# An attention block and a deformable convolution on one core: one of nine taps computed densely, eight gathered, samples in quarters of a tile

## The chip, the core and the metric

The kernel runs on one core of a Trainium2 chip. The metric is the device time of one execution in microseconds (us). A core has five engines with queues of their own: TensorE (PE; its weight loads are listed as PEld), VectorE (DVE), ScalarE (ACT), GpSimd (POOL) and SyncE (SP). They are ordered against each other by semaphores alone. TensorE writes to the accumulator memory PSUM, the other data lies in the on-chip memory SBUF or in HBM.

## The reference

Two layers run one after the other on x of shape 4 x 128 x 64 x 64.

```python
# layer 0: group norm, attention with 4 heads over 4096 positions, projection, skip
xn = group_norm(x)
q, k, v = split(einsum(xn, qkv_w) + qkv_b)
o = softmax(q @ k.T * hd**-0.5) @ v
x = einsum(o, proj_w) + proj_b + x
# layer 1: offsets from a 1x1 and a 3x3 convolution, then a modulated deformable convolution
offset_feat = conv1x1(concat([x, feat_s * 2]), W_off)
om = conv3x3(offset_feat, W_om) + b_om          # per group (8) and tap (9): dy, dx, mask
py, px = row - 1 + ky + dy, column - 1 + kx + dx
val = bilinear(feat_s, py, px) * sigmoid(mask)  # zero outside the image
out = relu(einsum(val, W_dcn) + b_dcn) + x
```

The feature map feat_s has the size of x here, so its resize is the identity. A bilinear sample is the sum over four neighbouring pixels, weighted by the distances; the same number is the sum over all pixels (Y, X) of relu(1 - |py - Y|) relu(1 - |px - X|) feat_s[Y, X].

## The kernel before

An image has 4096 positions. A step handles 512 queries (8 image rows), 8 steps an image, 32 steps in all, in loops that every engine walks by itself (`walk`). A tile is 128 positions; four tiles make a step, 128 the run. Tile t of step s is number 4s + t - 1, because the 3x3 convolution needs the row below: tile 0 of step s lies in the step before.

In a step, PE first computes all scores of the 512 queries in the layout that DVE needs for their maxima (64 pieces of 128 x 1024, line 466; `maxima` reduces each, line 641). `split_max` brings the maxima back as extra rows of the queries. Then come 32 key tiles of 128 keys: `scores` (lines 491 and 492) computes two pairs of heads, ACT takes the exponential of each pair (line 376), and `weigh` (lines 503 and 506) multiplies with the values and sums up. PE issues the scores of key tile kt + 1 ahead of the weighing of kt. Scores, maxima and small products share a ring of two PSUM slots of 128 x 1024 (`ring`): PE may fill a slot when its reader has counted up `ring_free`. Uses are numbered, and the number's parity is the slot.

Then DVE divides by the sums (line 663), PE projects, and the offset convolution (line 527) gives offsets and masks of the step. `points` turns them into indices and weights, a tile at a time.

POOL gathers: `gather` issues 72 indirect DMAs a tile (9 taps times 8 groups), each brings 64 numbers (4 neighbours times 16 channels) to each of 128 partitions (line 307), with three small additions on POOL after each two (line 304). One such addition a tile also takes the waits (line 282). The target `g` has two buffers of a whole tile. `sample_tile` on DVE weights the patches (line 744) and sums the four neighbours (line 747); PE transposes the nine taps in three rounds (line 538), ACT copies them, PE multiplies by the weights (line 543), ACT applies ReLU. Tile t of a step's four is sampled one step later: one behind the maxima, two inside the 32 key tiles, one at the end of the step. All engines but POOL take this work in the order written, so that a late gather holds up the attention behind it.

In the first four steps ACT also builds the tables of patches that are gathered from (`make_patches`).

Of the kernel before, what the change touches and what calls it, by code (L numbers as in the profile page):

```python
# [39 lines left out]
USES_ATT = USE_Q + USE_MAX + USE_M + USE_S + 1  # L40
# [5 lines left out]
assert USES_KV % 2 == 0 and USES_ATT % 2 == 0 and USES_OM % 2 == 0  # L46
# [3 lines left out]
DVE_KV, DVE_ATT, DVE_OM, DVE_POINTS, DVE_SAMPLE = 14, 9, 2, 11, 2  # L50


def build(nc, x, fs, fpad, wq, wk, wv, wproj, woff, wom, wdcn, cols, bv, bom, ident, grp,
# [7 lines left out]
    with ExitStack() as ctx:  # L61
# [56 lines left out]
        g = sb("g", [128, 2, SAMPLES, PATCH])  # L118
        val = sb("val", [128, SAMPLES * GC])
        vt = sb("vt", [128, TAPS, 128])  # L120
        rl = sb("rl", [128, 128])
        carrier = sb("carrier", [128, 2 + SAMPLES // RUN * RESTS])
# [4 lines left out]
        w4 = ps_x[1][:, 0:SAMPLES * 4]  # L127
# [14 lines left out]
        gathered = [sem(f"gathered{t}") for t in range(SUB)]  # L142
        val_ready = sem("val_ready")
        x_full, x_free = sem("x_full"), sem("x_free")
        relu_used, out_stored = sem("relu_used"), sem("out_stored")
        dve_kv, dve_att, dve_om, dve_points = sem("dve_kv"), sem("dve_att"), sem("dve_om"), sem("dve_points")
        dve_sample, dve_feats = sem("dve_sample"), sem("dve_feats")
# [11 lines left out]
        CUTS = (0, KT // 3, 2 * KT // 3, KT)  # L159

# [5 lines left out]
        def before_kv(b, k):  # L166
            return b * (USES_KV // 2 + STEPS_B * (USES_ATT // 2 + USES_OM // 2)) + k // 2

        def before_att(s, b, k):
            return s * (USES_ATT // 2 + USES_OM // 2) + b * (USES_KV // 2) + USES_KV // 2 + k // 2  # L170

        def before_om(s, b, k):
            atts = STEPS * (USES_ATT // 2) if isinstance(s, int) and s == STEPS else s * (USES_ATT // 2) + USES_ATT // 2
            return atts + b * (USES_KV // 2) + USES_KV // 2 + s * (USES_OM // 2) + k // 2
# [43 lines left out]
        def walk(eng, prepare, step):  # L218

            prepare(0)  # L220
            for s in range(4):
                step(s, 0)
            with eng.Fori(4, STEPS_B) as s:
                step(s, 0)
            with eng.Fori(1, B) as b:
                prepare(b)
                with eng.Fori(0, STEPS_B) as i:
                    step(b * STEPS_B + i, b)
            for s in range(STEPS, STEPS + 2):
                step(s, B - 1)  # L230

        @block.sync
        def _(sp):
# [19 lines left out]
            def step(s, b):  # L253
                attend, _, _, late, _ = does(s)
                if attend:
# [7 lines left out]
                    for dst, parts in zip((q1, q2), QPART_ROWS):  # L263
                        for r, part in enumerate(parts):
                            sp.dma_start(dst[r * HD:(r + 1) * HD, :, :],
                                         q_parts[part, :, :].rearrange("(h d) n -> d h n", d=HD)).then_inc(q_loaded, 16)
                if late:
# [4 lines left out]
            walk(sp, prepare, step)  # L272
# [3 lines left out]
        def _(pool):  # L276
# [15 lines left out]
            def gather(b, u, t):  # L292
                n = tile_number(u, t)
                pool.wait_ge(idx_ready[t], uses_of(u, t))
                if positive(n - 1):
                    pool.wait_ge(val_ready, n - 1)
                if positive(n):
                    pool.wait_ge(rested, n)
                carry_waits(n)
                for j in range(SAMPLES):  # L300
                    if j % RUN == 0:
                        for r in range(RESTS):
                            col = 2 + j // RUN * RESTS + r
                            last = nc.gpsimd.tensor_tensor(carrier[:, col:col + 1], carrier[:, 0:1], carrier[:, 0:1], ALU.add)  # L304
                        if j + RUN == SAMPLES:
                            last.then_inc(rested, 1)
                    nc.gpsimd.indirect_dma_start(  # L307
                        out=g[:, t % 2, j, :], out_offset=None, in_=patches[b],
                        in_offset=bass.IndirectOffsetOnAxis(ap=idx[:, t, j:j + 1], axis=0),
                    ).then_inc(gathered[t], 16)  # L310
# [559 lines left out]
```

## Time and profile before

| | |
|---|---|
| median of 3 runs | 13711.89 us (13710.2 to 13713.62) |
| the profiled execution | 13703.45 us |
| its span, first to last instruction | 13701.5 us |
| POOL busy | 81% |
| PE, DVE, ACT busy | 52%, 38%, 17% |
| mean granted clock of PE | 0.748 |

The span is what the profile's rows cover; about 2 us of the execution lie around it. Busy time is counted per engine; POOL's time between two gathers, listed as idle, is its own issue time. An engine's idle time is put down to what ended it.

### The profile page before, as it was taken

The numbers are of one execution on the slowest core, as the hardware profiler recorded it, in microseconds if no ns is written. First come the engines' busy times: TensorE is split into PE (matmuls) and PEld (weight loads), VectorE is DVE, ScalarE is ACT, GpSimd is POOL, SyncE is SP. The second block draws the span as 40 slices with busy tenths as digits, with TensorE's granted clock in tenths as the row PEclk, the third lists the DMA queues.
The fourth block names the chain that finished last, engine by engine and source line by source line (L and its number), as shares of the span: only waits on it lengthen the run. The fifth ranks groups of instructions, "written<-read, shape, count | busy, mean of one in ns | idle before, by whom it ended". The sixth has DMA issues, their size and how long they took to land.

```text
span 13701.5 us, 117708 instructions
## 1 busy us (share of the span) xinstructions
PE 7089.2 (52%) x35572; PEld 2756.8 (20%) x35572; DVE 5205.9 (38%) x5468; ACT 2384.1 (17%) x2845; POOL 11067.2 (81%) x23173
## 2 busy tenths in 40 slices
PE   5665555555554555455655455545465545545510
PEld 1222221212221211222212122212122112212100
DVE  3344444234443234442434442344442344432311
ACT  2221211211111211111211112111122111112100
POOL 0778888888888888888888888888888888888887
PEclk8887777777777777777877777777777777777755
DMA  3222111112111111112111111111211111111100
GB/s 94 83 78 64 46 29 29 29 30 56 29 28 29 26 28 29 29 29 55 33 28 29 28 29 29 26 28 29 62 29 29 24 29 29 29 29 26 27 24 22
DMA packets 474388, 494.36 MB, mean 36 GB/s; under 512 B 165808, under 2 KB 273712, under 8 KB 473648
## 3 DMA queue, kind: packets, MB, share of 16 engines
q0 software_dynamic: 294912, 302.58, 9.2%
q1 hardware_dynamic: 80816, 111.56, 3.0%
q10 hardware_dynamic: 97920, 71.35, 1.7%
q8 instruction: 343, 5.62, 0.2%
q14 instruction: 397, 3.25, 0.1%
HBM read 415.62 MB, written 69.21 MB: 35 GB/s over the span
## 4 chain that ended last, share of the span: by engine, by line
POOL 78%; issue 17%; DVE 2%; ACTq 1%; ACT 1%; PE 1%; DMA 1%; POOLq 0%; SPq 0%; DVEq 0%
POOL g L307 62%; POOL carrier L304 16%; DVE mx L641 2%; ACTq L344 1%; ACT p L376 0%; ACT patch_out L352 0%; PE ring L527 0%; DMA k_parts<-v 0%; POOL carrier L282 0%; DMA patches<-patch_out 0%; ACTq L355 0%; DVE val L747 0%; DVE g L744 0%; PE ps_x L543 0%; DMA q<-q_parts 0%
## 5 line engine op out<-in xcount | busy, mean ns | idle before, releaser
L307 POOL DMA_INDIRECT g<-patches,idx x9216 | 8786.0, 953 | 2105.7 <-issue 2051.7
L538 PE MATMUL ps_x<-ident_s,val 128*128 128x128 f32 x1152 | 284.7, 426 | 4444.1 <-DVE val L747 4442.3
L641 DVE TENSOR_REDUCE mx<-ring 128x1 f32<-128x1024 f32 x2048 | 2344.0, 1216 | 313.2 <-PE ring L466 313.2
L744 DVE TENSOR_TENSOR g<-g,ps_x 128x4608 f32<-128x4608 f32 x128 | 634.1, 4954 | 4734.3 <-DMA g<-patches,idx 4730.0
L376 ACT ACTIVATE p<-ring 128x1024 f32<-128x1024 f32 x2048 | 1989.8, 1021 | 2010.9 <-PE ring L492 1718.0
L304 POOL TENSOR_TENSOR carrier<-carrier 128x1 f32<-128x1 f32 x13824 | 2262.1, 200 | 87.9
L466 PE MATMUL ring<-k,q 128*128 128x512 bf16 x4096 | 1479.5, 451 | 1220.1 <-DVE mx L641 820.5
L491 PE MATMUL ring<-q,k 128*128 128x512 bf16 x4096 | 1610.4, 393 | 296.2 <-ACT p L376 228.6
L492 PE MATMUL ring<-q,k 67*128 67x512 bf16 x4096 | 1600.8, 391 | 0.0
L388 ACT COPY vt<-ps_x 128x512 f32<-128x512 f32 (+1 forms) x384 | 171.0, 481 | 7342.6 <-PE ps_x L538 7342.6
L538 PEld LDWEIGHTS ps_x<-ident_s,val 128*128 128x128 f32 x1152 | 219.7, 215 | 4554.1 <-issue 3792.0
L503 PE MATMUL ps_o<-p,v 128*32 128x512 f32 x8192 | 1115.4, 617 | 8.0 <-ACT p L376 8.0
L506 PE MATMUL ps_l<-p,ones_s 128*32 128x512 f32 x8192 | 1086.3, 603 | 0.0
L747 DVE TENSOR_REDUCE val<-g 128x1152 f32<-128x4608 f32 x128 | 1006.2, 7861 | 4.4
L663 DVE RECIPROCAL shared<-ps_l 128x512 f32<-128x512 f32 x32 | 107.4, 3358 | 1818.2 <-PE ps_l L506 1818.2
L466 PEld LDWEIGHTS ring<-k,q 128*128 128x128 bf16 x4096 | 247.2, 101 | 2483.8 <-DVE mx L641 2046.5
L491 PEld LDWEIGHTS ring<-q,k 128*128 128x128 bf16 x4096 | 407.1, 99 | 1538.8 <-issue 722.0
L527 PE MATMUL ring<-wom_s,win 128*128 128x216 f32 x2340 | 499.1, 381 | 110.5 <-DVE win L691 110.5
L543 PE MATMUL ps_x<-vt,wdcn_s 128*128 128x128 f32 x2304 | 511.1, 414 | 68.6 <-ACT vt L388 68.6
L527 PEld LDWEIGHTS ring<-wom_s,win 128*128 128x128 f32 x2340 | 480.3, 213 | 166.6 <-issue 139.4
L543 PEld LDWEIGHTS ps_x<-vt,wdcn_s 128*128 128x128 f32 x2304 | 478.2, 318 | 105.6 <-ACT vt L388 105.6
L492 PEld LDWEIGHTS ring<-q,k 67*128 67x128 bf16 x4096 | 410.3, 100 | 374.0 <-issue 39.3
(95 smaller groups left out, 2463.5 us busy)
## 6 DMA issues: line engine op xcount, KB each, us to landing
g<-patches,idx POOLq DMA_INDIRECT x9216
patch_in<-in_fpad ACTq DMA_DIRECT2D x544, 64.0 KB
patches<-patch_out ACTq DMA_DIRECT2D x136, 256.0 KB
k<-k_parts SPq DMA_DIRECT2D x96, 256.0 KB, 6.4
q<-q_parts SPq DMA_DIRECT2D x192, 128.0 KB, 3.1
k_parts<-v SPq DMA_DIRECT2D x16, 768.0 KB, 7.6
q_parts<-p SPq DMA_DIRECT2D x32, 384.0 KB, 2.6
p<-in_x SPq DMA_DIRECT2D x4, 2048.0 KB, 8.9
```

The costliest lines, as they stand in the source:

```text
L304: last = nc.gpsimd.tensor_tensor(carrier[:, col:col + 1], carrier[:, 0:1], carrier[:, 0:1], ALU.add)
L307: nc.gpsimd.indirect_dma_start(out=g[:, t % 2, j, :], out_offset=None, in_=patches[b], in_offset=bass.IndirectOffsetOnAxis(ap=idx[:, t, j: ...
L376: nc.scalar.activation(p[:, n % 4, :, :], ring[u % 2][:, :, :], ACT.Exp, scale=SCALE)\
L466: last = mm(ring[u % 2][:, i, :], q1[:, h, sub * 128:(sub + 1) * 128], k1[:, h, lo:lo + 512], start=True, stop=True)
L491: mm(ring[u % 2][:, i, :], k1[:, h, n], q1[:, h, :], start=True, stop=False)
L492: last = mm(ring[u % 2][:, i, :], k2[0:67, h, n], q2[:, h, :], start=False, stop=True)
L503: mm(ps_o[h * HD:(h + 1) * HD, :], v[:, kt, h * HD:(h + 1) * HD], p[:, (2 * kt + h // 2) % 4, h % 2, :], start=kt == 0, stop=kt == KT - 1)
L506: last = mm(ps_l[h * HD:(h + 1) * HD, :], ones_s[:, :], p[:, (2 * kt + h // 2) % 4, h % 2, :], start=kt == 0, stop=kt == KT - 1)
L527: last = mm(ring[k % 2][:, i, 0:OMC], lhs, wom_s[:, tap, :], start=tap == 0, stop=tap == TAPS - 1)
L543: last = mm(ps_x[1][:, 0:128], wdcn_s[:, tap, :], vt[:, tap, :], start=tap == 0, stop=tap == TAPS - 1)
L641: V.tensor_reduce(mx[:, n, c:c + 1], ring[u % 2][:, :, :], AX.XY, ALU.max).then_inc(ring_free[u % 2], 1)
L747: V.tensor_reduce(val[:, :].rearrange("p (j c) -> p j c", c=GC), g[:, t % 2, :, :].rearrange("p j (k c) -> p j c k", c=GC), AX.X, ALU.add)\
```

## The change

The ninth tap isn't gathered any more (DENSE = 1, PICKED = 8). For its 8 groups the sample is computed as a sum over the whole image. `distances` puts the tile's columns and rows into PSUM, ACT makes the hat functions relu(1 - |d|) of them (`make_hats`), 8 groups times 128 wide along X and 64 along Y. `columns_of_group` multiplies the X hats by the feature map (64 x 64 rows of 16 channels, two matmuls, one for each half of the image), which leaves 64 rows times 16 channels per position in a ring slot. `dense_group` on DVE multiplies them by the Y hats in the slot and sums over the rows; the mask follows for the 8 groups together. The feature map lies in SBUF (`fx`), and is loaded once an image by SP. There are 32 key tiles and 32 pairs of tile and group in a step, so each key tile takes one group, and its ring use stands between the two pairs of scores. The hats come ahead of every eighth key tile.

The eight gathered taps are handled in four parts of two taps. `g` has four buffers of a part (one tile together). Parts of three tiles are sampled at key tiles 1, 4, 7, ... 31, the rest at the end of the step and between the four quarters of the maxima. Weights of a part go to the same PSUM bank as its transposes, and the product with W_dcn is made part by part, one part later.

```diff
-        CUTS = (0, KT // 3, 2 * KT // 3, KT)
+DENSE = 1
+PICKED = TAPS - DENSE
+PARTS = 4
+EXP_PARTS = (1, 4, 7, 10, 13, 16, 19, 22, 25, 28, 31)
...
-        g = sb("g", [128, 2, SAMPLES, PATCH])
+        g = sb("g", [128, PARTS, 2 * GROUPS, PATCH])
...
+                if fresh:
...
+                        sp.dma_start(fx[i * WIDTH:(i + 1) * WIDTH, :, :],
+                                     fpad[bass.ds(b, 1), rows, :].rearrange("o (y x) c -> x (o y) c", x=PADW)[1:1 + WIDTH])\
+                            .then_inc(fx_loaded, 16)
...
             def gather(b, u, t):
                 n = tile_number(u, t)
...
-                if positive(n - 1):
-                    pool.wait_ge(val_ready, n - 1)
...
-                carry_waits(n)
-                for j in range(SAMPLES):
...
+                for part in range(PARTS):
...
+                    used = part_number(u, t, part) - PARTS + 1
+                    if positive(used):
+                        pool.wait_ge(val_ready, used)
+                    carry_waits(part_number(u, t, part))
+                    for j in range(CUTS[part] * GROUPS, CUTS[part + 1] * GROUPS):
...
+            def make_hats(s, b, t):
...
+                    nc.scalar.activation(wide, ring[k % 2][:, :, :].rearrange("p i n -> p (i n)"), ACT.Abs,
+                                         bias=plus_x, scale=-1.0).then_inc(ring_free[k % 2], 1)
...
+                    nc.scalar.activation(high, ring[k % 2][:, 0, :], ACT.Abs).then_inc(ring_free[k % 2], 1)
...
+                nc.scalar.activation(hats[:, :], hats[:, :], ACT.Relu, bias=ones_s[:, 0:1], scale=-1.0).then_inc(hats_ready, 1)
...
+            def distances(s, b, t):
...
+                    for j in range(GROUPS):
+                        at = d * GROUPS + j
+                        last = mm(ring[k % 2][:, j // 4, (j % 4) * 128:(j % 4 + 1) * 128],
+                                  dpos[:, t, 1, at:at + 1].to_broadcast([128, 128]), ident_s[:, :], start=True, stop=True)
...
+            def columns_of_group(s, b, t, j, d, fresh):
+
+                k = dense_use(s, t, j, d)
+                wait_slot_free(pe, before_att(s, b, k), k)
...
+                for i in range(2):
+                    rows = slice(i * WIDTH, (i + 1) * WIDTH)
+                    last = mm(ring[k % 2][:, i, :].rearrange("p (y c) -> p y c", c=GC), hx[rows, at:at + 128],
+                              fx[rows, :, j * GC:(j + 1) * GC], start=True, stop=True)
+                last.then_inc(ring_full, 1)
...
                 for pair in range(2):
...
+                    scores_of_pair(s, b, kt, pair)
+                    if dense and pair < DENSE:
+                        columns_of_group(s, b, t, j, pair, fresh)
...
+            def sample_part(s, t, part):
...
+                picked = g[:, part, 0:j1 - j0, :]
+                patch = picked.rearrange("p j (k c) -> p (j k) c", c=GC)
+                then(V.tensor_tensor(patch, patch, w4.unsqueeze(2).to_broadcast([128, (j1 - j0) * 4, GC]), ALU.mult))
...
+            def dense_group(s, b, t, j):
...
+                    cells = ring[k % 2][:, :, :].rearrange("p i (y c) -> p (i y) c", c=GC)
+                    then(V.tensor_tensor(cells, cells, hy[:, at * HEIGHT:(at + 1) * HEIGHT].unsqueeze(2).to_broadcast([128, HEIGHT, GC]),
+                                         ALU.mult))
+                    V.tensor_reduce(dval[:, t % 2, at * GC:(at + 1) * GC], cells.rearrange("p y c -> p c y"), AX.X, ALU.add)\
+                        .then_inc(ring_free[k % 2], 1)
...
+                    for kt in range(KT):
+                        if kt // KT_TILE in dense_tiles(s):
+                            dense_group(s, b, kt // KT_TILE, kt % KT_TILE)
+                        for t, part in parts_at(s, kt):
+                            sample_part(s - 1, t, part)
```

PE in the key loop before, the scores of one key tile and the weighing of the one ahead of it (L491 and L492 are the two halves of a score product, L503 and L506 the weighing, `ring_free0` and `ring_free1` the counts of the two slots):

```order
L491 MATMUL ring<-q,k 128x512 [waits ring_free1]
L492 MATMUL ring<-q,k 128x512
L491 MATMUL ring<-q,k 128x512
L492 MATMUL ring<-q,k 128x512
L491 MATMUL ring<-q,k 128x512 [waits ring_free0]
L492 MATMUL ring<-q,k 128x512
L491 MATMUL ring<-q,k 128x512
L492 MATMUL ring<-q,k 128x512
L503 MATMUL ps_o<-p,v 32x512 [waits ring_free0,ring_free1]
L503 MATMUL ps_o<-p,v 32x512 x3
L506 MATMUL ps_l<-p,ones_s 32x512 x4
```

The same place in the changed kernel (L607 and L608 are the scores, L641 the dense product, L663 the weighing):

```order
L607 MATMUL ring<-q,k 128x512 [waits ring_free0]
L608 MATMUL ring<-q,k 128x512
L607 MATMUL ring<-q,k 128x512
L608 MATMUL ring<-q,k 128x512
L641 MATMUL ring<-fx,hats 128x512 [waits ring_free1]
L641 MATMUL ring<-fx,hats 128x512
L257 REGISTER_ALU
L607 MATMUL ring<-q,k 128x512 [waits ring_free0]
L608 MATMUL ring<-q,k 128x512
L607 MATMUL ring<-q,k 128x512
L608 MATMUL ring<-q,k 128x512
L663 MATMUL ps_o<-p,v 32x512 [waits ring_free1]
```

Before, the two pairs of scores took one slot each. Now both take the same slot, the dense product the other, and the next key tile begins with the slot of the dense product.

DVE in the key loop before, between two sampled tiles of a step (L739 makes weights, L744 and L747 are the sampling, L755 adds a finished tile):

```order
L739 TENSOR_TENSOR ps_x<-lu 128x288 [waits x_free]
L205 ISA
L744 TENSOR_TENSOR g<-g,ps_x 128x4608 [waits gathered0,dve_sample]
L205 REGISTER_ALU
L747 TENSOR_REDUCE val<-g 128x1152 [waits x_full,dve_sample]
L752 REGISTER_ALU
L755 TENSOR_TENSOR feat_old<-feat_old,rl 128x128 [waits x_free]
```

DVE in the key loop of the changed kernel, at a key tile that also samples a part (L957 and L959 are the dense product's multiplication and sum, L931, L937 and L938 the part):

```order
L957 TENSOR_TENSOR ring<-ring,hats 128x1024 [waits ring_full]
L275 REGISTER_ALU
L959 TENSOR_REDUCE dval<-ring 128x16 [waits dve_dense]
L928 REGISTER_ALU
L931 TENSOR_TENSOR ps_x<-lu 128x64 [waits vt_ready]
L275 ISA
L934 REGISTER_ALU [waits dve_sample]
L937 TENSOR_TENSOR g<-g,ps_x 128x1024 [waits gathered0]
L275 REGISTER_ALU
L938 TENSOR_REDUCE val<-g 128x256 [waits dve_sample]
```

DVE's key loop held two tiles; now it holds 32 dense groups and 11 parts, and an instruction of a part that waits for its gather stands ahead of the next dense group.

## Rows read from the trace of the kernel before

**Rows 1.** The page: busy time by engine, and the chain that ended last:

```profile
PE 7089.2 (52%) x35572; PEld 2756.8 (20%) x35572; DVE 5205.9 (38%) x5468; ACT 2384.1 (17%) x2845; POOL 11067.2 (81%) x23173
...
POOL 78%; issue 17%; DVE 2%; ACTq 1%; ACT 1%; PE 1%; DMA 1%; POOLq 0%; SPq 0%; DVEq 0%
```

**Rows 2.** Groups by line: shapes, count | busy us, mean ns | idle before, releaser:

```profile
L641 DVE TENSOR_REDUCE mx<-ring 128x1 f32<-128x1024 f32 x2048 | 2344.0, 1216 | 313.2 <-PE ring L466 313.2
...
L747 DVE TENSOR_REDUCE val<-g 128x1152 f32<-128x4608 f32 x128 | 1006.2, 7861 | 4.4
L744 DVE TENSOR_TENSOR g<-g,ps_x 128x4608 f32<-128x4608 f32 x128 | 634.1, 4954 | 4734.3 <-DMA g<-patches,idx 4730.0
L543 PE MATMUL ps_x<-vt,wdcn_s 128*128 128x128 f32 x2304 | 511.1, 414 | 68.6 <-ACT vt L388 68.6
...
L517 PE MATMUL ring<-fs_s,woff_s 128*128 128x512 f32 x64 | 59.2, 1030 | 0.0
...
L626 DVE TENSOR_TENSOR v<-ring,bv_s 128x1024 f32<-128x1024 f32 x16 | 19.2, 1222 | 48.5 <-DMA k_parts<-v 33.4 <-PE ring L448 15.1
```

**Rows 3.** Timeline of POOL: start us, us, engine, line, operation [idle before]:

```profile
5076.01 0.95 POOL L307 DMA_INDIRECT g<-patches,idx  x1 [0.15 <-issue]
...
5078.87 0.95 POOL L307 DMA_INDIRECT g<-patches,idx  x1 [0.15 <-issue]
```

**Rows 4.** The one instruction per tile that takes POOL's waits: first and last start:

```profile
L282 POOL TENSOR_TENSOR carrier<-carrier x128: 192/201/291, 393.4 to 13574.1; 128x1 f32<-128x1 f32 x128
```

**Rows 5.** Timeline of DVE, one step in the middle of the run:

```profile
5136.91 3.36 DVE L663 RECIPROCAL shared<-ps_l 128x512 f32<-128x512 f32 x1 [47.46 <-PE ps_l L506]
...
5177.44 0.30 DVE L730 TENSOR_TENSOR lu<-lu,om 128x144 f32<-128x144 f32 x1
...
5193.22 0.25 DVE L714 TENSOR_SCALAR tmp<-base_s,steps_s 128x72 f32<-128x72 f32 x1
...
5217.51 73.49 DVE L641 TENSOR_REDUCE mx<-ring 128x1 f32<-128x1024 f32 x64 [9.72 <-PE ring L466]
...
5308.60 0.22 DVE L647 TENSOR_REDUCE nm<-mx 128x16 f32<-128x64 f32 x1
```

**Rows 6.** Timeline of PE, one key tile:

```profile
5002.52 0.39 PE L491 MATMUL ring<-q,k 128*128 128x512 bf16 x1
...
5004.37 1.07 PE L503 MATMUL ps_o<-p,v 128*32 128x512 f32 x8
...
5006.23 0.39 PE L491 MATMUL ring<-q,k 128*128 128x512 bf16 x1
```

**Rows 7.** Timeline of ACT in the same step:

```profile
5003.68 1.94 ACT L376 ACTIVATE p<-ring 128x1024 f32<-128x1024 f32 x2 [1.76 <-PE ring L492]
...
5316.71 1.02 ACT L376 ACTIVATE p<-ring 128x1024 f32<-128x1024 f32 x1 [4.61 <-PE ring L492]
```

**Rows 8.** Two stretches: us, busy time of each engine, granted clock, DMA:

```profile
5000.00:5031.00 31.00, 31.00 (x204) 9.37 (x206) 0.00 (x0) 16.88 (x18) 26.01 (x55) 1.00 0.10 24
5260.00:5291.00 31.00, 15.75 (x52) 2.95 (x52) 31.00 (x29) 0.00 (x0) 25.85 (x54) 1.00 0.10 24
```

**Rows 9.** Timeline of ACT in step 0, where tables of patches are made:

```profile
199.81 1.94 ACT L376 ACTIVATE p<-ring 128x1024 f32<-128x1024 f32 x2 [2.42 <-issue]
...
204.69 1.94 ACT L376 ACTIVATE p<-ring 128x1024 f32<-128x1024 f32 x2 [2.43 <-issue]
```

**Rows 10.** Timeline of DVE at the start and the end of the run:

```profile
21.89 4.84 DVE L596 BATCH_NORM_STATS2 bns<-p 128x6 f32<-128x512 f32 x8
...
94.17 0.55 DVE L632 TENSOR_SCALAR shared<-xs,gn 128x512 f32<-128x512 f32 x1 [2.68 <-DMA fs_s<-in_fs]
...
412.24 72.67 DVE L641 TENSOR_REDUCE mx<-ring 128x1 f32<-128x1024 f32 x64 [9.49 <-PE ring L466]
...
13678.53 4.96 DVE L744 TENSOR_TENSOR g<-g,ps_x 128x4608 f32<-128x4608 f32 x1 [82.17 <-DMA g<-patches,idx]
```

**Rows 11.** DMA issues: KB each, median us from issue to landing:

```profile
p<-in_x SPq DMA_DIRECT2D x4, 2048.0 KB, 8.9
```

More of the change, by code:

```diff
@@ new lines, in exps @@
+            def exps(s, b, kt):
+                if kt % KT_TILE == 0 and kt // KT_TILE in dense_tiles(s):
+                    make_hats(s, b, kt // KT_TILE)
+                for pair in range(2):
+                    u = score_use(s, kt, pair)
+                    n = 2 * kt + pair
+                    wait_slot_full(act, before_att(s, b, u), u)
+                    used = s * KT + (kt - 1)
+                    if positive(used):
+                        act.wait_ge(p_used, used)
+                    nc.scalar.activation(p[:, n % 4, :, :], ring[u % 2][:, :, :], ACT.Exp, scale=SCALE)\
+                        .then_inc(ring_free[u % 2], 1)
+                if isinstance(s, int) and s < B:
+                    for j in range(kt * TABLE_TILES // KT, (kt + 1) * TABLE_TILES // KT):
+                        make_patches(s, j)
@@ L396, in step @@
+            def step(s, b, fresh):
                 attend, offsets, sample, late, _ = does(s)
@@ L546, in step, with align @@
-            def step(s, b):
+            def align(n, part):
+                pe.wait_ge(vt_ready, n * PARTS + part + 1)
+                if part == 0 and positive(n):
+                    pe.wait_ge(relu_done, n)
+                taps = tuple(range(CUTS[part], TAPS if part == PARTS - 1 else CUTS[part + 1]))
+                for i, tap in enumerate(taps):
+                    last = mm(aligned, wdcn_s[:, tap, :], vt[:, i, :], start=tap == 0, stop=tap == TAPS - 1)
+                last.then_inc(vt_used, 1)
@@ L547, in step @@
+            def step(s, b, fresh):
                 attend, offsets, sample, late, _ = does(s)
@@ L781, in step @@
-                if late:
-                    add_tile(s - 2, 3)
-                if 0 in sample:
-                    add_tile(s - 1, 0)
-                if 1 in sample:
-                    sample_tile(s - 1, 1)
-                if attend:
+                    for sub in range(SUB):
+                        maxima(s, b, sub, sub + 1)
+                        if late:
+                            sample_part(s - 2, 3, sub)
+                    split_max(s, b, att)
+                    if (1 <= s) if isinstance(s, int) else True:
+                        points(s - 1, 3)
```

429 lines of the change are left out of this document (273 added, 156 removed).

## The prediction

> **What bounds the kernel now.** I read the page first. POOL is busy in 81% of the span, PE in 52%, DVE in 38%, and the chain that ended last is 78% POOL and 17% issue [rows 1]. So the gathers are to be followed. In POOL's timeline a pair of gathers with its three small additions returns every 5078.87 - 5076.01 = 2.86 us [rows 3]. A tile has 36 pairs, 103.0 us; the instruction that takes POOL's waits comes 128 times between 393.4 and 13574.1 us, which is 103.8 us a tile, so 0.8 us a tile is something else [rows 4]. 393 + 128 x 103.8 + some 25 at the end is the span: POOL never waits. DVE waits 4730 us for gathered data [rows 2]. That is 148 us in each of the 32 steps, but it isn't all free: PE runs key tiles while DVE waits. How much room a step has must come from its chain of work, once the gather is shorter.
>
> **What the change takes from POOL.** A tile keeps 32 pairs: 91.5 us, the 0.8, and 0.3 for three more waiting instructions, 92.6 us. 128 tiles are 11,853 us in place of 13,284. If nothing else moved the gain would be 1,430 us. A step of four tiles is then 370 us of POOL, and I work out what the rest of a step needs when no gather is waited for.
>
> **One key tile with dense work.** Now a key tile takes 5006.23 - 5002.52 = 3.71 us, half of it scores (1.85), half weighing [rows 6]; PE is busy all of the time at granted clock 1.00, which is 2.4 GHz [rows 8]. Afterwards the two ring slots carry three uses: scores of pair 0, the dense product, scores of pair 1. Pair 0 of the next key tile takes the slot which DVE has to empty of the dense product. So the loop goes round in: half the scores (0.93), the dense product, hand-off, DVE's multiplication, DVE's sum, hand-off. The hand-off is 5003.68 - (5002.52 + 0.93) = 0.23 us [rows 6, 7].
> The dense product is two f32 matmuls of 512 columns on different halves of the array's rows. No row shows that. Eight f32 instructions on four different column strips take 1.07 us [rows 6], two rounds of 0.53. An f32 matmul is two instructions: two halves side by side are two rounds, 1.07 us; one after another four, 2.1; and at 1.03 us an instruction, as at L517 [rows 2], 4.1. I take 1.07, since the strips of L503 do run side by side.
> DVE's multiplication of 128x1024 in PSUM by a repeated factor: 1.22 us as at L626, and L744 gives the same rate (4954 ns for 4608) [rows 2]. The sum reads cells that are 64 bytes apart. From below it is L641's 1.22 us for 1024 contiguous cells in PSUM; L747, which also steps 64 bytes, but in SBUF, takes 7861 ns for 4608, or 1.75 us for 1024 [rows 2]. I take 1.75, because the step is the same; 2.3 would be as much again above it.
> Together 0.93 + 1.07 + 0.23 + 1.22 + 1.75 + 0.23 = 5.43, with a small gap 5.46 us. PE's own work (1.85 + 1.85 + 1.07 = 4.8) and ACT's two exponentials (1.94) [rows 7] fit inside. 32 key tiles: 175 us, where they are 119 now.
> The Trainium skill (Advanced Engine Details and Errata, Memory Cachelines) says that an access which moves to a new line each time is slower, with lines of 16 bytes in SBUF and 8 in PSUM; L747 agrees, and by that rule the sum stays on the slow end, while without it the key tile would be 4.93 us.
>
> **Hats.** Four times a step the distances for a tile stand ahead of a key tile, and no dense product starts before the hats are made from them. PE: eight 128-column f32 products at 511.1 us / 1152 = 0.44 us (L543) [rows 2], 3.5 us; two of 512 columns, 2.1; then ACT's absolute value (0.55, half of an exponential) and ReLU on 1536 columns (1.5, at the exponential's rate), two hand-offs: 8.1 us, less the first scores that run beside it, 7.2. Four: 29 us.
>
> **Sampling in quarters.** A part costs DVE 0.2 + 1.22 + 1.75 = 3.2 us; sixteen cost what four tiles of 4.95 + 7.86 cost now. In the key loop DVE has room, but where a part is sampled its 3.2 us and the next dense product's 1.22 + 1.75 stand in one row behind each other, with hand-off 6.4 us in place of 5.46: 0.9 for each of 11 parts, 10 us. In the maxima nothing covers the four parts there: 13 us. The part behind the last key tile delays the end of the step by 3.2 us.
>
> **The step.** From the division by the sums (5136.91) to the second tile's points (5177.74) 40.8 us; the part, 3.3; points, next queries and the first maxima 5217.51 - 5193.22 = 24.3, the maxima 73.5 [rows 5]; four parts 13; from the last maxima to the first exponentials 5316.71 - 5308.60 = 8.1 [rows 5, 7]; the key loop 175 + 29 + 10; 3.2; small copies (positions, mask) 2.4. The sum is 383 us, over POOL's 370. So the bound passes from POOL to the ring between PE, ACT and DVE, and POOL gets 12 us of waiting a step.
> POOL's buffer is now four parts instead of two tiles. After the last part in the key loop POOL may go on for 4 x 23.15 us plus the part in the tail, 115 us; the part at the first quarter of the next maxima is used after 3.2 + 40.8 + 3.3 + 24.3 + 18.4 + 3.2 = 93. That holds, with 22 us to spare.
>
> **The whole.** Start: POOL begins at 393 as before. The first maxima of step 1 end at 412.24 + 72.67 = 485 [rows 10]. In steps 0 to 3 ACT also makes patches, 4.87 us a key tile (204.69 - 199.81) [rows 9]; of that 2.93 aren't exponentials, and exponential, hand-off, second scores, hand-off, exponential (0.97 + 0.23 + 0.93 + 0.23 + 0.97) with those 2.93 behind make a dense key tile of 6.3. Step 1: 485 + 8 + 8 x 4.87 + 24 x 6.3 + three hats 22 + seven parts 6 = 711 at its last key tile. (POOL has filled its four parts at 485 and waits for the first to be used at about 578: a stall of 93 that is new.) Steps 2 and 3: 383 + 27 each, 820. Steps 4 to 31: 28 x 383 = 10,724. Three times a new image is prepared, 94.17 - 21.89 = 72 us [rows 10], now on the path, plus the reload of 2 MB of features: 8.9 us as x [rows 11], and as it comes in pieces of 128 numbers I put 13: 255. Behind the last key tile 25 parts of POOL, 579 less the 12 it is ahead, and 13 for the last part's way out (now 13701.5 - 13678.53 = 23 with a whole tile) [rows 10]: 580. Sum 711 + 820 + 10,724 + 255 + 580 = 13,090. The profiled span is 13,701.5 in an execution of 13,703.5, 8 below the median of the runs; with the 2 us around the span I forecast 13,090 us, 4.5% less.
>
> **Rivals.**
> 1. POOL stays the bound. For it: POOL is at 81% now, and the two sums are only 12 us apart. If the sum over strided cells goes at 1.22 us, a step is 366. Then 393 + 11,853 + 13, the late start (111 by the eleventh part), 52 for steps 2 and 3, and 64 for each image where the buffer runs dry: 12,620 us. Against it: L747.
> 2. Slower: the two halves of the dense product run one after another (2.1 us). Place: ring, each of 32 key tiles; 6.5 us instead of 5.46, 33 us a step, 30 steps: 14,080 us. It decides from 6.1 us a key tile on, since (13,703 - 13,090) / 30 = 20 us a step bring the gain to nothing. For it: nothing in the trace shows two row halves at once. Against it: L503's strips.
> 3. Hand-offs in quarters. Each part passes DVE, PE and ACT in order; 1.3 us more on each of 16 would be 20 us a step, 13,700 us: no change. Against it: DVE's idle time in the key loop.
> 4. PE falls to its lower clock inside the key loop. By rows: PE's 4.8 us become 9.5, 129 us a step more, 16,900 us. Against it: in the maxima PE is busy 15.75 of 31 us, with short waits for DVE, at granted clock 1.00 [rows 8]. The Trainium skill (TensorE: Matmul & The Clock Gate, A second HAM failure mode) tells of a kernel that cycles through PSUM banks with short idle times and swings between the two levels; the maxima do just that here and stay at the upper one.
>
> **Chances.** Forecast 0.50 (its own range 12,800 to 13,600: 5.0 to 6.0 us a key tile), rival 1 0.20, rival 2 0.17, rival 3 0.08, rival 4 0.05. Measurement tells 0.2% from nothing, some 27 us. Faster 0.50 + 0.20 + 0.03 = 0.73, same 0.04, slower 0.17 + 0.05 + 0.01 = 0.23. The range 12,500 to 14,090 leaves out 0.05 below, rival 4, and 0.06 of rival 2's longer end.
>
> **What would show it.** Exponentials of one key tile 5.5 us after those of the one before; POOL with some 12 us of waits for DVE a step, DVE nearly without waits for gathered data; the dense sum near 1.75 us; the two dense matmuls starting together. DVE still waiting for the gather in each part means rival 1; matmuls that end one behind the other, rival 2; a granted clock of 0.5 to 0.7 in the key loop, rival 4.

## The result: faster by 9%, and POOL still sets the time

The changed kernel takes 12481.21 us (8 runs, 12473.09 to 12487.38), the kernel before beside it 13712.75 us (8 runs, 13710.09 to 13717.55). The ratio is 0.9101, with a 95% interval from 0.9091 to 0.9111: 1,231 us less. I had forecast 13,090 us and a range that begins at 12,500 us. The sign was right; the size was half of what came, and the time lies below the range. The profiled execution took 12476.2 us, its span is 12474.4 us.

The line of busy times of the changed kernel stands against the first of [rows 1]:

```profile
PE 8835.7 (71%) x42228; PEld 3194.5 (26%) x42228; DVE 7736.2 (62%) x8925; ACT 2915.7 (23%) x3357; POOL 9824.9 (79%) x20485
```

PE has 1,750 us more to do and DVE 2,530 us more, but POOL, which sets the time, 1,240 us less, and its share has hardly moved: 81% before, 79% now. This alone speaks against the forecast, which let the bound pass from POOL to the ring between PE, ACT and DVE. POOL's waits say it plainly. The view of the instruction that takes them, one for each of the 512 parts (duration, first and last start; under it what its engine waited for, in us, and how often), corresponds to [rows 4]:

```profile
L363 POOL TENSOR_TENSOR carrier<-carrier x512: 193/202/1087, 391.4 to 12440.5; 128x1 f32<-128x1 f32 x171
...
  DVE idx L914: 390.6, 1
  DVE val L938: 297.7, 12
```

Behind the start POOL waits 12 times in all. The timeline of POOL shows the long ones: the start, and one at each new image (two of the four rows here):

```profile
572.19 0.20 POOL L363 TENSOR_TENSOR carrier<-carrier 128x1 f32<-128x1 f32 x1 [88.59 <-DVE val L938]
...
3070.95 0.20 POOL L363 TENSOR_TENSOR carrier<-carrier 128x1 f32<-128x1 f32 x1 [46.34 <-DVE val L938]
```

In most steps it waits for nothing. From first to last part POOL takes 12440.5 - 391.4 - 297.7 = 11,751 us for 511 parts, 23.0 us each, 92.0 us a tile (103.8 before). So the gain adds up: 128 x (103.8 - 92.0) = 1,510 us of gathers less, 298 us of waits more, some 15 less at the ends: 1,227 us between the two spans.

The groups by line (count | busy us, mean ns | idle before, releaser) correspond to [rows 2]:

```profile
L392 POOL DMA_INDIRECT g<-patches,idx x8192 | 7820.4, 955 | 1870.3 <-issue 1801.6
L957 DVE TENSOR_TENSOR ring<-ring,hats 128x1024 f32<-128x1024 f32 x1024 | 1259.5, 1230 | 2501.7 <-PE ring L641 2485.7
...
L826 DVE TENSOR_REDUCE mx<-ring 128x1 f32<-128x1024 f32 x2048 | 2379.7, 1218 | 308.7 <-PE ring L583 308.7
...
L959 DVE TENSOR_REDUCE dval<-ring 128x16 f32<-128x1024 f32 x1024 | 1253.9, 1225 | 35.4
...
L938 DVE TENSOR_REDUCE val<-g 128x256 f32<-128x1024 f32 x512 | 958.8, 1873 | 17.5
...
L937 DVE TENSOR_TENSOR g<-g,ps_x 128x1024 f32<-128x1024 f32 x512 | 625.1, 1221 | 467.2 <-DMA g<-patches,idx 440.8
```

Three things are to be seen. A gather costs what it did (955 ns). DVE waits 440.8 us for gathered data, where it waited 4730 us; it waits 56 times in the 512 parts, so a late gather now holds up only some of them. And L959, the dense sum over cells 64 bytes apart, takes 1225 ns, as long as the maxima over contiguous cells (L826, 1218 ns), while L938, with the same step in SBUF, takes 1873 ns.

PE's timeline over one key tile and the hats behind it (start us, us, engine, line, operation [idle before]) corresponds to [rows 6]:

```profile
5003.42 0.39 PE L607 MATMUL ring<-q,k 128*128 128x512 bf16 x1
...
5004.39 1.13 PE L641 MATMUL ring<-fx,hats 64*128 64x512 f32 x4
5005.66 0.39 PE L607 MATMUL ring<-q,k 128*128 128x512 bf16 x1
...
5006.63 1.07 PE L663 MATMUL ps_o<-p,v 128*32 128x512 f32 x8
...
5008.49 2.05 PE L619 MATMUL ring<-ident_s,dpos 128*128 128x128 f32 x16
5010.38 1.02 PE L625 MATMUL ring<-dpos,ident_s 128*128 128x512 f32 x2
...
5014.55 1.13 PE L641 MATMUL ring<-fx,hats 64*128 64x512 f32 x4 [1.42 <-ACT hats L466]
```

Between 5003.42 and 5008.49 no row has an idle time: scores 0.97, dense product 1.27, scores 0.97, weighing 1.86, in all 5.07 us. PE itself is the limit of a key tile, not the ring. The same period stands in ACT's timeline, in the first exponentials of two key tiles (5.08 us), and the hats in the middle of it: from one key tile's first exponential to the next 5014.40 - 5004.58 = 9.82 us, 4.75 more:

```profile
5004.58 1.02 ACT L478 ACTIVATE p<-ring 128x1024 f32<-128x1024 f32 x1 [1.89 <-PE ring L608]
...
5012.92 1.57 ACT L466 ACTIVATE hats<-hats,ones_s 128x1536 f32<-128x1536 f32 x1
5014.40 1.00 ACT L478 ACTIVATE p<-ring 128x1024 f32<-128x1024 f32 x1
...
5115.36 1.02 ACT L478 ACTIVATE p<-ring 128x1024 f32<-128x1024 f32 x1 [1.89 <-PE ring L608]
...
5120.44 1.02 ACT L478 ACTIVATE p<-ring 128x1024 f32<-128x1024 f32 x1 [1.88 <-PE ring L608]
```

Steps are read from one division by the sums to the next, in DVE's timeline:

```profile
697.78 3.35 DVE L848 RECIPROCAL shared<-ps_l 128x512 f32<-128x512 f32 x1
...
1462.30 3.35 DVE L848 RECIPROCAL shared<-ps_l 128x512 f32<-128x512 f32 x1
...
4799.54 3.34 DVE L848 RECIPROCAL shared<-ps_l 128x512 f32<-128x512 f32 x1
5167.13 3.35 DVE L848 RECIPROCAL shared<-ps_l 128x512 f32<-128x512 f32 x1
...
11894.33 3.35 DVE L848 RECIPROCAL shared<-ps_l 128x512 f32<-128x512 f32 x1
```

A step is 367.6 us (4799.54 to 5167.13), which is four tiles of POOL's 92.0. Steps 2 and 3 take longer (382), and behind them POOL's buffer is full, so that the next two steps need 354 and 358 us only.

### The profile page after: what moved, and what is told of

Its sections match the earlier page's. It is cut to its first block and busy times, and to the rows that moved or that the text cites. A ratio compares the mean times of both kernels' runs of the same rounds, so it can differ in the third digit from the quotient of the medians.

```text
span 12474.4 us, 138495 instructions
## 1 busy us (share of the span) xinstructions
PE 8835.7 (71%) x42228; PEld 3194.5 (26%) x42228; DVE 7736.2 (62%) x8925; ACT 2915.7 (23%) x3357; POOL 9824.9 (79%) x20485
## 5 line engine op out<-in xcount | busy, mean ns | idle before, releaser
L392 POOL DMA_INDIRECT g<-patches,idx x8192 | 7820.4, 955 | 1870.3 <-issue 1801.6
L957 DVE TENSOR_TENSOR ring<-ring,hats 128x1024 f32<-128x1024 f32 x1024 | 1259.5, 1230 | 2501.7 <-PE ring L641 2485.7
L583 PE MATMUL ring<-k,q 128*128 128x512 bf16 x4096 | 1748.8, 525 | 1237.2 <-DVE mx L826 817.7
L826 DVE TENSOR_REDUCE mx<-ring 128x1 f32<-128x1024 f32 x2048 | 2379.7, 1218 | 308.7 <-PE ring L583 308.7
L388 POOL TENSOR_TENSOR carrier<-carrier 128x1 f32<-128x1 f32 x11776 | 1928.4, 199 | 69.7
L607 PE MATMUL ring<-q,k 128*128 128x512 bf16 x4096 | 1593.8, 389 | 301.4 <-ACT p L478 128.8
L608 PE MATMUL ring<-q,k 67*128 67x512 bf16 x4096 | 1579.9, 386 | 0.0
L641 PE MATMUL ring<-fx,hats 64*128 64x512 f32 x4096 | 1193.6, 661 | 235.2 <-ACT hats L466 182.0
L959 DVE TENSOR_REDUCE dval<-ring 128x16 f32<-128x1024 f32 x1024 | 1253.9, 1225 | 35.4
L663 PE MATMUL ps_o<-p,v 128*32 128x512 f32 x8192 | 1096.5, 607 | 3.3 <-ACT p L478 3.3
L938 DVE TENSOR_REDUCE val<-g 128x256 f32<-128x1024 f32 x512 | 958.8, 1873 | 17.5
L937 DVE TENSOR_TENSOR g<-g,ps_x 128x1024 f32<-128x1024 f32 x512 | 625.1, 1221 | 467.2 <-DMA g<-patches,idx 440.8
L607 PEld LDWEIGHTS ring<-q,k 128*128 128x128 bf16 x4096 | 402.5, 98 | 1941.3 <-ACT p L478 1082.3
L499 ACT COPY vt<-ps_x 128x256 f32<-128x256 f32 (+1 forms) x512 | 203.2, 397 | 2795.5 <-PE ps_x L711 2053.7
L363 POOL TENSOR_TENSOR carrier<-carrier 128x1 f32<-128x1 f32 x512 | 105.7, 207 | 698.0 <-DVE idx L914 390.6
L641 PEld LDWEIGHTS ring<-fx,hats 64*128 64x128 f32 x4096 | 317.8, 189 | 710.5 <-issue 413.2
```

The costliest lines, as they stand in the source:

```text
L392: nc.gpsimd.indirect_dma_start(out=g[:, part, j - CUTS[part] * GROUPS, :], out_offset=None, in_=patches[b], in_offset=bass.IndirectOffsetO ...
L583: last = mm(ring[u % 2][:, i, :], q1[:, h, sub * 128:(sub + 1) * 128], k1[:, h, lo:lo + 512], start=True, stop=True)
L607: mm(ring[u % 2][:, i, :], k1[:, h, n], q1[:, h, :], start=True, stop=False)
L608: last = mm(ring[u % 2][:, i, :], k2[0:67, h, n], q2[:, h, :], start=False, stop=True)
L641: last = mm(ring[k % 2][:, i, :].rearrange("p (y c) -> p y c", c=GC), hx[rows, at:at + 128], fx[rows, :, j * GC:(j + 1) * GC], start=True, ...
L663: mm(ps_o[h * HD:(h + 1) * HD, :], v[:, kt, h * HD:(h + 1) * HD], p[:, (2 * kt + h // 2) % 4, h % 2, :], start=kt == 0, stop=kt == KT - 1)
```

## The experiments

Theory P: POOL bounds the changed kernel (it sets the length of a step); the chain of attention steps would allow some 356 us a step, 12 less than POOL needs. Theory M: the dense sum is fast because it reads PSUM; in SBUF the same step would cost 1.9 us. The rival to P is the forecast itself, in which the chain bounds. Each time is the median of the kernel's runs, the ratio is against the kernel before on the same chip.

| kernel | us | ratio, 95% |
|---|---|---|
| changed | 12481 | 0.9101 [0.9091, 0.9111] |
| e1, dense product summed in SBUF | 12637 | 0.9225 [0.9207, 0.9244] |
| e10, dense sum made twice | 13018 | 0.9503 [0.9484, 0.9522] |
| e2, both dense matmuls on the same rows | 12996 | 0.9487 [0.9468, 0.9506] |
| e4, two additions in place of three | 12219 | 0.8921 [0.8906, 0.8936] |
| e3, early parts in step 1 | 12494 | 0.9099 [0.9083, 0.9114] |
| e7, e3 and e4 together | 12211 | 0.8892 [0.8877, 0.8906] |
| e5, quarters without the dense tap | 13806 | 1.0055 [1.0038, 1.0071] |
| e9, before with two additions | 13125 | 0.9559 [0.9543, 0.9575] |
| e13, before with one addition | 12518 | 0.9122 [0.9107, 0.9137] |
| e8, changed with one addition | 12167 | 0.8883 [0.8869, 0.8898] |
| e12, e4 with products thrice | 12629 | 0.9217 [0.9201, 0.9232] |

### e1: the dense sum reads SBUF

```diff
+        prod = sb("prod", [128, HEIGHT * GC])
...
+                    if j > 0:
+                        kp = dense_use(s, t, j - 1, d)
+                        wait_slot_read(dve, before_att(s, b, kp), kp)
...
+                    summed = prod[:, :].rearrange("p (y c) -> p y c", c=GC)
-                    then(V.tensor_tensor(cells, cells, hy[...], ALU.mult))
-                    V.tensor_reduce(dval[...], cells.rearrange("p y c -> p c y"), AX.X, ALU.add)
+                    then(V.tensor_tensor(summed, cells, hy[...], ALU.mult))
+                    V.tensor_reduce(dval[...], summed.rearrange("p y c -> p c y"), AX.X, ALU.add)
```

> DVE writes the dense product into SBUF and sums from there, with the same step of 64 bytes; everything else stays. Theory M (the memory decides): the step costs nothing in PSUM and costs as in the patches' sum in SBUF, so the sum goes from 1.225 to about 1.87 us, the key tile from 5.07 to about 5.8, a step's chain from about 355 to 378 us, over POOL's 367.6; in all about 12,870 us. Rival L (the length of what is summed decides, 64 cells here and 4 in the patches): the sum stays near 1.23 us and the time at 12,480 to 12,520.

The sum's row (duration ns min/median/max), and POOL's wait for val:

```profile
L964 DVE TENSOR_REDUCE dval<-prod x1024: 1857/1890/1936, 537.9 to 12577.9; 128x16 f32<-128x1024 f32 x171
```

```profile
POOL carrier L364 <- DVE val L939: 481.8, 69, 88.4
```

The same numbers, the same step of 64 bytes, one other memory: 1.89 us in place of 1.22. Theory M holds, and rival L has fallen, as the length of the sum is the same. The time went up by 156 us only, where I had expected 390, since a step went from 367.6 to some 371 us: POOL's twelve waits became 69. A key tile is 5.4 us and not the 5.8 expected, because 0.3 to 0.4 of the 0.67 us more lie beside PE's own work; PE waits 0.22 to 0.31 us for DVE's sum in most key tiles of this trace. This run is also the forecast's own case, a sum that costs even more than the 1.75 taken there, and it comes to 12,637 us, not to 13,090. So the sum alone doesn't explain the miss.

### e10: the dense sum made twice

```diff
+        xtra = sb("xtra", [128, GC])
...
+                    V.tensor_reduce(xtra[:, :], cells.rearrange("p y c -> p c y"), AX.X, ALU.add)
```

> DVE makes the dense sum twice, once into a tile that nobody reads. Theory: the ring PE, DVE, PE has about 12 us of room in a step and no more; 1.225 us more make the key tile 6.3 us, the step's chain about 395, and about 13,400 us in all, so the forecast's way of adding up holds and only its term was off. Rival: DVE is idle for two thirds of the key loop and covers it, POOL stays the bound, 12,480 to 12,520 us.

13,018 us, and most steps of 384 to 386 us. POOL's waits for val are 861.7 us in 73 times. 32 x 1.22 = 39 us of DVE more in a step made it 17 us longer: 12 us were the chain's room under POOL, and 10 don't show, so that a part of the second sum lies beside other work (a key tile is 5.83 us, in which PE waits 0.6 to 0.7 us for DVE). With 17 more us the chain bounds, as P has it; my size for it (395) was too high.

### e2: both dense matmuls on the same rows

Both matmuls read partitions 0 to 63; the lower half of the image is left out of the sum.

```diff
-                    last = mm(ring[...], hx[rows, at:at + 128], fx[rows, :, j * GC:(j + 1) * GC], start=True, stop=True)
+                    last = mm(ring[...], hx[0:WIDTH, at:at + 128], fx[0:WIDTH, :, j * GC:(j + 1) * GC], start=True, stop=True)
```

> Both dense matmuls of a group read the first 64 partitions of hats and feature map (so the upper half of the image is summed twice and the lower half left out). Theory: the two halves ran side by side before, and now run one after the other, about 2.2 us instead of 1.26; the key tile becomes about 6.0 us, the step's chain 385, 13,090 us in all. Rival: they ran one after the other already, and nothing changes: 12,480.

The group of the dense matmuls, which in the changed kernel has 1193.6 us:

```profile
L641 PE MATMUL ring<-fx,hats 64*128 64x512 f32 x4096 | 2104.1, 637 | 206.6 <-ACT hats L466 180.7 <-DMA fx<-in_fpad 23.6 <-issue 1.2
```

On the same rows a dense product takes 2104 / 1024 = 2.05 us, on two halves of the rows 1.17. They do run side by side in the changed kernel. A key tile is 5.72 us, most steps 382 to 385, the time 12,996 us. Rival 2 was thus decided against; where it had held, the kernel would still have been faster, by 5%.

### e4 and e8: POOL relieved further

POOL's small additions after each two gathers are two (e4) or one (e8) in place of three.

```diff
-RUN, RESTS = 2, 3
+RUN, RESTS = 2, 2
```

> POOL makes two small additions after each two gathers instead of three. Theory P (POOL bounds the steps): a pair goes from 2.86 to 2.70 us, a tile from 92.0 to about 87, and the step from 367.6 to the chain's about 355; 12,100 to 12,200 us. Rival C (the chain of PE and DVE bounds already): only the tail after the last attention gets shorter, 12,450. Rival D (the gathers take the time that the additions leave): 12,480.

> The changed kernel with one small POOL addition after each two gathers in place of three. With two the chain of attention steps bound already (356 us a step, POOL waiting 599 us for val), so theory P expects nothing more: 12,190 to 12,230, and POOL waiting some 500 us longer. Rival (POOL still bounds part of the step): 12,050 or below.

In e4, POOL's wait for val and two divisions of its DVE timeline:

```profile
POOL carrier L363 <- DVE val L938: 598.9, 108, 93.6
```

```profile
4743.20 3.35 DVE L848 RECIPROCAL shared<-ps_l 128x512 f32<-128x512 f32 x1
5099.37 3.35 DVE L848 RECIPROCAL shared<-ps_l 128x512 f32<-128x512 f32 x1
...
11678.61 3.35 DVE L848 RECIPROCAL shared<-ps_l 128x512 f32<-128x512 f32 x1
```

Less work on POOL and nothing else: 262 us less (12,219 us, 19 above what I had expected), which shows that POOL bounded the changed kernel. Now it waits 108 times, and a step is 356 us: this is the chain's own time. POOL alone would need less: a step has 32 x 4 pairs of gathers, and at 0.13 us an addition (e13 below) that is 367.6 - 128 x 0.13 = 351 us. One addition less again (e8) leaves the step at 354 to 357 us, and POOL waits 1,103 us for val. Still e8 is 52 us shorter than e4, with intervals of the ratio that don't overlap, and 23 below what I had expected. I had left out the end: behind the last division POOL has to bring the parts of the last tiles, and nothing else is left to do. That is 12211.7 - 11678.6 = 533 us in e4 and 12154.8 - 11657.6 = 497 us in e8. This makes 36 of the 57 us between the two spans; the other 21 are steps shorter by up to 2 us, which I haven't traced further. e8 is the shortest kernel of the study, 11.2% below the kernel before.

### e12: the eight products of the hats, three times

On top of e4, so that the chain bounds and a longer chain shows at once:

```diff
-                    for j in range(GROUPS):
+                    for j in 3 * list(range(GROUPS)):
```

> The changed kernel with two small POOL additions after each two gathers (12,219 us, steps of 356 us set by the chain and not by POOL), with the eight products that spread the distances for the hats made three times over into the same place: 64 matmuls more in a step. By the prediction's size of the eight (3.5 us) a step grows by 28 us to 384 and the time by about 860 us to 13,080; by the eight's time in the trace of the changed kernel (1.95 us) by 15.6 us to 372 and the time by about 480 us to 12,700. Rival: TensorE has room there and the time stays at 12,219.

```profile
4896.39 3.35 DVE L848 RECIPROCAL shared<-ps_l 128x512 f32<-128x512 f32 x1
5268.06 3.34 DVE L848 RECIPROCAL shared<-ps_l 128x512 f32<-128x512 f32 x1
```

A step of the same stretch is 371.7 us, 15.5 more than e4's; most steps lie between 370 and 373. 64 products more: 0.23 to 0.24 us each, 1.9 us for the eight. That is their time in PE's timeline (5008.49 to 5010.38), and it is all on the path. My 3.5 us came from L543's mean of 0.44 us.

### e9 and e13: the kernel before with fewer additions

```diff
-RUN, RESTS = 2, 3
+RUN, RESTS = 2, 2
```

and in e13 the same line with one.

> The kernel before with two small POOL additions after each two gathers in place of three, nothing else. Theory P says that POOL bounds the kernel before (103.8 us a tile, 128 tiles), so that 18 additions fewer a tile, some 0.33 us each, shorten a tile to about 98 and the time by 128 x 5.9 = 750 us to about 12,960, without the dense tap. Rival R (the additions leave room that the gathers' transfers need; without it each gather takes as much longer): 13,712, with gathers longer than before's 953 ns or so.

> The kernel before with one small POOL addition after each two gathers in place of three; the run e11_before_rests1 was the kernel before itself, its number of additions unchanged, and so says nothing of this. The first 18 additions fewer a tile gave 608 us (0.26 us each). If that goes on, 12,516 us, as short as the dense tap with three additions (12,481), with POOL all but unbroken. Rival R (with one addition the gathers wait for their transfers): above 12,700, and gathers that take clearly longer than 957 ns.

> The kernel before with one small POOL addition after each two gathers in place of three. The first 18 fewer a tile gave 608 us (0.26 us for each addition). If that goes on, 12,516 us, as short as the dense tap with three additions (12,481), with POOL all but unbroken. Rival R (with one addition the gathers wait for their transfers): above 12,700, and gathers that take clearly longer than 957 ns.

The run e11 was the kernel before itself, by a slip in its number of additions. It came to 13698.9 us against 13698.94 (ratio 0.9999, 0.9989 to 1.0008) and says only that two sets of runs of one kernel agree within 0.1%. e9 gained 608 us and e13 1,206 us. The texts above count 18 additions fewer in a tile, and that is wrong: a tile of the kernel before has 36 pairs of gathers, so one addition less for each pair is 36 fewer. L304 has 13,824 additions in the kernel before, 9,216 in e9 and 4,608 in e13. So an addition costs POOL 608 / 4,608 = 1,206 / 9,216 = 0.13 us. The gathers' and the additions' groups of e13:

```profile
L307 POOL DMA_INDIRECT g<-patches,idx x9216 | 8814.0, 956 | 2102.9 <-issue 2055.0 <-POOL carrier L304 6.4
L304 POOL TENSOR_TENSOR carrier<-carrier 128x1 f32<-128x1 f32 x4608 | 966.2, 210 | 85.3
```

A gather still takes 956 ns, so rival R has fallen, and POOL bounds the kernel before with hardly a gap (behind the start it waits once for val, 43.5 us). With one addition the kernel before is as short as the changed kernel with three. What the additions are there for, no run here shows. My time for e9 was too short by 165 us, since 18 x 0.33 = 5.9 us a tile were expected and 36 x 0.13 = 4.75 came; the forecast for e13 came out, as it took over the 608 us and not the price of one addition.

### e5: the quarters without the dense tap

All nine taps are gathered in four parts; hats, distances and dense products are left out.

```diff
-DENSE = 1
+DENSE = 0
-CUTS = tuple(min(2 * part, PICKED) for part in range(PARTS + 1))
+CUTS = (0, 2, 4, 6, 9)
```

> No tap is sampled densely: all nine are gathered, but in the four parts of the changed kernel (two, two, two and three taps), so the hats, the distances, the dense products and the rows of features in SBUF are left out. This is the change's quarters alone. Theory P: POOL has 36 gathers a tile again, 103.8 us, 128 times, as before; the quarters give nothing, and the start and the images' borders cost some of POOL's time: 13,700 to 13,870, POOL all but unbroken, DVE waiting for gathers some 4,500 us in all. Rival Q (the finer hand-over by itself brings part of the 1,231 us gained): below 13,550.

13,806 us, 0.55% slower than before. The quarters bring nothing by themselves: POOL's gathers are as many as before, and it waits somewhat more (in the kernel before the wait for val is 15.4 us, once):

```profile
POOL carrier L365 <- DVE val L940: 137.9, 7, 51.8
```

That doesn't say that the dense tap would gain as much without quarters: a whole-tile buffer beside the dense tap wasn't tried.

### e3 and e7: an earlier start

In step 1 seven parts (of two tiles) are sampled at key tiles 1, 3, 5, 16, 22, 25 and 31 instead of 13 and later, so that POOL needn't wait 88.6 us at 572.19.

```diff
-            k = EXP_PARTS.index(kt) if kt in EXP_PARTS else len(EXP_PARTS)
+            places = EXP_PARTS if not isinstance(s, int) or s != 1 else (-4, -3, -2, -1, 1, 3, 5, 16, 22, 25, 31)
+            k = places.index(kt) if kt in places else len(EXP_PARTS)
```

> In the first attention step the seven sampled parts are taken at the key tiles 1, 3, 5, 16, 22, 25 and 31 in place of 13 to 31; all else is as in the changed kernel. Theory P (POOL bounds the changed kernel from end to end, so that each of its waits is paid): the wait of POOL for val near the start, 88.6 us at 572.19, falls to some 20 us, and the time goes down by about as much, 65 to 75 us, to about 12,410. Rival (the chain of attention steps bounds, and what POOL gains at the start it loses by later waits): 12,480, with POOL's later waits longer by some 70 us.

> Both edits: the early parts of the first attention step, and two small POOL additions after each two gathers in place of three. With two additions alone POOL waited 599 us for val, so the chain of attention steps (356 us each) bounds there. Theory P, with the chain as the next bound: the chain's start is earlier by nothing that the early parts give except what DVE waits for gathers in steps 1 to 3; 12,150 to 12,220. Rival (POOL still bounds with two additions): 12,218 less the whole 70 us, 12,150 or below.

The long wait is gone, and nothing is gained: 12,494 us. POOL's waits for val in the first 2,500 us, e3's row first (us in total, times, longest), then the changed kernel's:

```profile
POOL carrier L364 <- DVE val L939: 146.3, 9, 36.3
```

```profile
POOL carrier L363 <- DVE val L938: 147.3, 7, 88.6
```

One wait of 88.6 us has become several of up to 36, with the same sum. In step 1 POOL still waits 63 us in place of 93, and the 30 us won are waited away in step 2 (53 us in place of 24, by POOL's timeline). Steps 2 and 3, in which ACT makes patches, take 382 us in both kernels, 14 more than POOL needs. Here the rival was right, for the early steps only: in a stretch where the chain is the slower one, POOL's lead is worth nothing. e7 agrees with e4 (ratios 0.8892 and 0.8921, intervals that just meet).

## Why the prediction was wrong

By stages, in the profiled execution (the measured ones are differences of the divisions above, and the span's end):

| stage | forecast | measured |
|---|---|---|
| to the division of step 1 | 711 | 697.8 |
| steps 2 and 3 | 820 | 764.5 |
| steps 4 to 31 with three images | 10,979 | 10,432.0 |
| behind the last division | 580 | 580.1 |
| sum | 13,090 | 12,474.4 |

**The step that failed** is the one that lets the bound pass to the ring: 383 us against POOL's 370. POOL's sum was right to 1% (92.0 us a tile for 92.6). The chain's was 27 us too long (356 us in e4), and as only 12 lay between the two, the order turned round.

**Its term that failed first is the dense sum**: 1.75 us taken from L747 [rows 2], because the step was the same, 1.225 measured. I chose by the step and not by the memory, and e1 shows that the memory decides. The lower bound, L641's 1.22, was the right row. With it a key tile came out at 4.93 us; it is 5.07, as PE's own work, which I had put at 4.8, fills it. The difference of 0.39 us, 32 times, makes 12 us of the 27.

**The second is the hats**: 7.2 us put, 4.75 measured, four times 2.45, 10 us. Of it 1.6 is the eight products (e12). L543's mean [rows 2] was no price for a row of such products behind each other. Of the last 5 us, 1.4 are the 11 sampled parts (0.77 for 0.9 each, see below); the rest I can't place.

By e1 a sum of 1.89 us gives a key tile of 5.4 us, close to the 5.46 of the forecast, and yet a step of 371 and 12,637 us: with the right price of the hats alone the chain would have come out near POOL's 370.

**Three images.** 85 us each on the path, 61 measured: a step with a new image is some 428 us in place of 367. That is 72 of the 547 us in the third line of the table, the steps themselves the rest (28 x 17).

**Steps 2 and 3.** 410 us each, 382 measured. The same two terms are in them.

**What held.** The dense product side by side, 1.07 put and 1.13 to 1.27 measured (e2). The multiplication, 1.22 and 1.23. The wait at the start, 93 and 88.6, and its place. The work behind the last division, 580 and 580.1.

**What came out by luck.** A part in the key loop, 0.9 us more: where a sampled part stands, the next first exponential comes after 5.83 us (5083.60 to 5089.43) in place of 5.07. The size nearly fits, but not the reason. The forecast had DVE's instructions in one row on the path. In the trace PE goes without a wait from the weighing to its own small matmuls for the part (products with W_dcn and transposes, 5087.51 to 5088.28), and these 0.77 us are what the key tile grows by.

**The rivals.** Rival 1, POOL stays the bound, was the case; it stood at a chance of 0.20 and gave 12,620 us on the very condition that came true. Its 144 us too much are POOL's tile (128 x 0.6 = 77) and new waits (355 put, 298 measured); the rest is 10. I had made the right sum and let one row decide its chance. DVE waits for a gather in 56 of the 512 parts, and not in each, as the forecast's sign for this rival had it. Rival 2 fell by e2, and rival 3 by the 0.8 us a part. Rival 4 fell for most of the key loop, where the granted clock is 1.00, the upper level. It is lower from the tail of a step, where PE has little to do, into the maxima, and also near the end of the key loop, behind two waits of PE that a late gather caused (us, busy times of PE, PEld, DVE, ACT, POOL, clock, DMA; then two rows of PE's timeline):

```profile
5200.00:5220.00 20.00, 1.04 (x4) 0.64 (x4) 15.02 (x50) 1.76 (x2) 16.67 (x36) 0.50 0.11 25
...
5340.00:5360.00 20.00, 19.46 (x112) 6.05 (x114) 12.40 (x11) 8.55 (x10) 16.66 (x36) 1.00 0.11 24
...
5510.00:5520.00 10.00, 5.65 (x14) 1.57 (x14) 5.90 (x5) 1.40 (x2) 8.39 (x20) 0.68 0.10 25
```

```profile
5512.39 0.44 PE L711 MATMUL ps_x<-ident_s,val 128*128 128x128 f32 x2 [2.68 <-DVE val L938]
5514.79 0.61 PE L607 MATMUL ring<-q,k 128*128 128x512 bf16 x1 [1.96 <-DVE dval L959]
```

The scores behind these waits take 0.61 us an instruction in place of 0.39. Nothing here shows that this cost time: POOL set the length of these steps. In e4, where the chain sets it, the last 60 us of a step are at 1.00 (5396 to 5456). The forecast's words on the maxima don't hold for the changed kernel. From 5260 to 5280 they run at a clock of 0.63, behind a part between two quarters for which PE waits 3.92 us, and at 0.91 in the next 20 us. DVE's pace hardly changes with it: its 16 maxima of a quarter take 18.8 us in the one and 18.4 in the other.

**The pages.** The Trainium skill (Advanced Engine Details and Errata, Memory Cachelines) has an access to a new line each time pay; for SBUF e1's 1890 ns agrees. For PSUM it says that a pattern that isn't contiguous slows down matmuls, and I had carried it over to a read by DVE: 1225 ns against 1218 for contiguous cells says that this was wrong. The swing between two clock levels that the Trainium skill tells of (TensorE: Matmul & The Clock Gate, A second HAM failure mode) didn't come from three uses passing through two slots, as the key loop without longer waits stays at 1.00. The fall to 0.68 stands behind waits of 2.68 and 1.96 us.

**Range and chance.** The measured time lies 19 us under the lower end. The range should have reached rival 1's own uncertainty below 12,620: a tile of 92.0 and the shorter waits alone bring it to 12,486. That the sign came out right is owed to the gathers left out: by either bound the step is shorter than the 414 us or so before, so the sign says nothing for the forecast's mechanism.

## What to carry to other kernels

Where two engines' sums lie within a few per cent of each other, work out the forecast at both ends of every term that isn't read from the same operation in the same memory, and give the case in which the bound doesn't move its full weight. Take the price of a strided access from a row of that memory. An engine that never waits may be relieved by anything that it does: here leaving out two of three small additions, a number in one line, gave as much as computing a ninth of the samples elsewhere, and both together were worth some 2.5% more than either, since the next bound lay 12 us away.

## What was not expected of the hardware

- DVE sums 1024 f32 cells that lie 64 bytes apart in 1225 ns in PSUM and in 1890 ns in SBUF; contiguous cells in PSUM take 1218 ns.
- Two f32 matmuls of 64 rows on the two halves of the rows take 1.17 us together, 2.05 us on the same half.
- A small POOL addition, which has 200 to 210 ns in its own row, costs POOL 0.13 us in a row of gathers.
- PE's granted clock was 0.68 in 10 us of a key loop behind waits of 2.68 and 1.96 us, and 1.00 in the same loop where no such waits stand.
- A f32 product of 128 columns costs 0.23 to 0.24 us in a row of such products at the upper clock, where the mean of another line was 0.44.
